# Clearing the row table and loading the first weight pieces inside the first cross attention, with fewer opening fillers

## The diff under test

The clear of x_rows takes its zeros from the end of the arena (a memset by VectorE at the start) and is issued in xa0 after the loads of sequence 10; pieces 0 and 1 are loaded there after sequence 12. A piece's load is issued ahead of the store of the piece two before it. The fillers ahead of xa0 go from 56 to 20. GpSimd's memset of piece_out is gone, and three of its small copies move from between xa0 and sa to the start of ssm.

```diff
--- before.py
+++ after.py
@@ -264,6 +264,7 @@
         ring = [arena[:, i * PIECES * PIECE:(i + 1) * PIECES * PIECE].bitcast(F16).rearrange("p (j n) -> p j n", j=PIECES)
                 for i in range(RING)]
         weight_cols = arena[:, :].bitcast(F16)
+        zeros = arena[:, RING * PIECES * PIECE - ROW:]
         piece_in = sb("piece_in", 2 * PIECE)
         piece_out = sb("piece_out", 4 * PIECE, F16)
         half_before, half_ones = sb("half_before", P, F16), sb("half_ones", P, F16)
@@ -372,7 +373,7 @@
         biases_split, chosen_, h_turned, hid_hi, hid_lo, out_taken = (
             sem(n) for n in ("biases_split", "block_chosen", "block_h_turned", "block_hid_hi", "block_hid_lo", "block_taken"))
         x_stored, prepared, added, hot_ready = (sem(n) for n in ("x_stored", "row_prepared", "rows_added", "hot_ready"))
-        cleared, tables_near, credited = sem("cleared"), sem("tables_near"), sem("credited")
+        cleared, zeroed, tables_near, credited = sem("cleared"), sem("zeroed"), sem("tables_near"), sem("credited")
         dve_chain, pool_chain = sem("dve_chain"), sem("pool_chain")
         dve_passed, pool_passed, act_passed, sp_passed = (sem(e + "_passed") for e in ("dve", "pool", "act", "sp"))
         made = sem("made")
@@ -443,6 +444,14 @@
                     q = slice(r * SEQ, (r + 1) * SEQ)
                     sp.dma_start(mask_i[q, s * KEYS:(s + 1) * KEYS], msrc).then_inc(mask_loaded[s], 16)
                     sp.dma_start(gp[q, s * KEYS:(s + 1) * KEYS], gsrc).then_inc(mask_loaded[s], 16)
+
+            def load_piece(c):
+
+                if c < EXPERTS * PIECES:
+                    if c >= 2:
+                        sp.wait_ge(piece_split, c - 1)
+                    sp.dma_start(piece_in[:, (c % 2) * PIECE:(c % 2 + 1) * PIECE], t["w"][c, :, :])\
+                      .then_inc(piece_loaded[c % 2], 16)
 
             if "xa0" in RUN:
                 for b in range(2):
@@ -460,31 +469,26 @@
                     if 5 <= b < 9:
                         name = ("sa", "ffn", "four", "ssm")[b - 5]
                         sp.dma_start(W[name]["whole"], t[name]).then_inc(loaded[name][0], 16)
+                    if b == 10:
+                        sp.wait_ge(zeroed, 1)
+                        sp.dma_start(x_rows.rearrange("(b p) n -> p b n", p=BLOCK),
+                                     zeros.unsqueeze(1).broadcast_to([BLOCK, BLOCKS, ROW])).then_inc(cleared, 16)
+                    if b == 12:
+                        load_piece(0)
+                        load_piece(1)
             for name in ("xa1", "la", "moe"):
                 sp.dma_start(W[name]["whole"], t[name]).then_inc(loaded[name][0], 16)
 
-            def load_piece(c):
-                if c < EXPERTS * PIECES:
-                    if c >= 2:
-                        sp.wait_ge(piece_split, c - 1)
-                    sp.dma_start(piece_in[:, (c % 2) * PIECE:(c % 2 + 1) * PIECE], t["w"][c, :, :])\
-                      .then_inc(piece_loaded[c % 2], 16)
-
             def pass_piece(c):
 
                 sp.wait_ge(piece_split, c + 1)
+                load_piece(c + 2)
                 sp.dma_start(w_parts[c, :, :], piece_out[:, (c % 2) * 2 * PIECE:(c % 2 + 1) * 2 * PIECE])\
                   .then_inc(piece_stored[c % 2], 16)
-                load_piece(c + 2)
 
             hold(sp, G["xa0"]["c_split"], SEQS)
             for b in range(2):
                 load_context("xa1", b)
-            sp.wait_ge(made, 6)
-            sp.dma_start(x_rows.rearrange("(b p) n -> p b n", p=BLOCK),
-                         piece_out[:, 0:2 * ROW].bitcast(F32).unsqueeze(1).broadcast_to([BLOCK, BLOCKS, ROW])).then_inc(cleared, 16)
-            load_piece(0)
-            load_piece(1)
             for c in range(XA1_PIECES):
                 pass_piece(c)
             for k in range(XA1_STEPS):
@@ -521,6 +525,7 @@
                          x[:, :].rearrange("p (i n) -> p i n", n=D)).then_inc(x_stored, 16)
             sp.dma_start(t["out"][TOKENS:TOKENS + P, :], x[:, 0:D]).then_inc(x_stored, 16)
             hold(sp, G["la"]["xt"], TILES)
+            sp.wait_ge(cleared, 16)
             load_expert(2)
             announce_expert(2)
             sp.wait_ge(scattered, 16 * 2 * TILES)
@@ -971,7 +976,7 @@
                     gate(TILES - 1)
 
             pe.wait_ge(made, 4)
-            keep_warm(56, S)
+            keep_warm(20, S)
             if "xa0" in RUN:
                 cross("xa0")
             if "sa" in RUN:
@@ -1094,7 +1099,7 @@
             w = W["moe"]
 
 
-            pe.wait_ge(made, 8)
+            pe.wait_ge(made, 7)
             keep_warm(20, AB)
             pe.wait_ge(prep_dve, 6)
             chosen = kbuf[:, 128:192]
@@ -1516,8 +1521,6 @@
                     pool.wait_ge(piece_stored[s], 16 * n)
                     pool.sem_inc(pool_passed, 1)
                 both = piece_out[:, s * 2 * PIECE:(s + 1) * 2 * PIECE]
-                if s == 0 and isinstance(n, int) and n == 0:
-                    pool.wait_ge(cleared, 16)
                 src = piece_in[:, s * PIECE:(s + 1) * PIECE]
                 chain.link(pool.tensor_copy(both[:, 0:PIECE], src))
                 pool.tensor_tensor(both[:, PIECE:], src, both[:, 0:PIECE], ALU.subtract).then_inc(piece_split, 1)
@@ -1638,11 +1641,6 @@
 
             if "xa0" in RUN:
                 cross("xa0")
-            pool.wait_ge(*loaded["const"])
-            pool.tensor_copy(half_ident[:, :], ident).then_inc(made, 1)
-            pool.memset(piece_out[:, 0:2 * PIECE], 0.0).then_inc(made, 1)
-            pool.tensor_copy(half_before[:, :], W["const"]["before"]).then_inc(made, 1)
-            pool.tensor_copy(half_ones[:, :], ones[:, :]).then_inc(made, 1)
             if "sa" in RUN:
                 inner("sa")
                 pool.wait_ge(*loaded["xa1"])
@@ -1700,6 +1698,10 @@
                 cross("xa1")
             if "ssm" in RUN:
                 g, r = G["ssm"], G["rope"]
+                pool.wait_ge(*loaded["const"])
+                pool.tensor_copy(half_ident[:, :], ident).then_inc(made, 1)
+                pool.tensor_copy(half_before[:, :], W["const"]["before"]).then_inc(made, 1)
+                pool.tensor_copy(half_ones[:, :], ones[:, :]).then_inc(made, 1)
                 pool.wait_ge(*loaded["la"])
                 hold(pool, G["xa1"]["pv_done"], SEQS)
                 norm1 = W["la"]["norm1"].rearrange("p (n a) -> p n a", a=2)
@@ -1761,6 +1763,7 @@
         @block.vector
         def _(dve):
             chain = Chain(dve, dve_chain)
+            dve.memset(zeros, 0.0).then_inc(zeroed, 1)
             K = W["const"]
 
             def settle():
```

## The program it belongs to

```python
x = x + cross_attention(layernorm(x), ctx, gp, mask, ...)   # xa0: 16 heads, 256 keys, masked, probabilities times gp
x = x + self_attention(layernorm(x), ...)                   # sa
x = x + counted_relu_experts(layernorm(x), ...)             # ffn
x = x + cross_attention(layernorm(x), ctx, ...)             # xa1
x = x + state_space(layernorm(x), ...)                      # ssm
h = x + attention(rms_norm(x, norm1_w), Wq, Wk, Wv, Wo)     # la
x = h + moe(rms_norm(h, norm2_w), router_w, router_b, W1, b1, W2, b2, W3, b3)   # moe: 8 experts, top 2
```

## Baseline

| | |
|---|---|
| time, median of 3 runs | 917.38 us (915.62 to 918.81) |
| profiled execution: time, span | 917.04 us, 915.2 us |
| busy share TensorE, VectorE, ScalarE, GpSimd | 87%, 58%, 47%, 51% |
| x_rows<-piece_out, one issue of 2990 KB, to landing | 12.5 us |
| piece_in<-in_w, 96 issues of 256 KB, median to landing | 2.9 us |
| w_parts<-piece_out, 96 issues of 256 KB, median to landing | 2.0 us |
| span 9.4 to 18.0 (fillers): TensorE busy, granted clock | 8.59 us, 1.00 |
| span 215 to 300 (most of sa): TensorE busy, granted clock | 70.17 us, 0.88 |

### Profiler output for the unedited kernel

How to read it: one execution, slowest core, us unless ns; L and a number is a source line. 1 busy time by engine, 2 the same in 40 slices (tenths; PEclk the granted TensorE clock), 3 DMA queues, 4 the chain that set the end, 5 groups by cost and what they waited for, 6 DMA issues and landing times.

```text
span 915.2 us, 22512 instructions
## 1 busy us (share of the span) xinstructions
PE 796.8 (87%) x7813; PEld 589.1 (64%) x7813; DVE 533.9 (58%) x1448; ACT 428.7 (47%) x1495; POOL 469.0 (51%) x674
## 2 busy tenths in 40 slices
PE   5898998796987988899998868788689999999996
PEld 4776776685875434677776657666565565665664
DVE  3677787564874444688787477689453243332332
ACT  1777777244551442576667212588412333333322
POOL 5656664247666864887775158546735112112112
PEclk9999999997997999999999999999989999999999
DMA  6128321565555221555534420414273285155112
GB/s 215 44 73 268 98 76 44 203 197 173 155 168 165 69 92 58 186 174 161 168 111 155 171 108 1 138 58 131 92 243 112 69 261 169 29 163 173 19 13 24
DMA packets 65613, 115.01 MB, mean 126 GB/s; under 512 B 6368, under 2 KB 22496, under 8 KB 64992
## 3 DMA queue, kind: packets, MB, share of 16 engines
q1 hardware_dynamic: 59120, 106.29, 35.8%
q0 software_dynamic: 4080, 5.15, 3.4%
q10 hardware_dynamic: 2304, 2.13, 0.9%
HBM read 78.99 MB, written 34.55 MB: 124 GB/s over the span
## 4 chain that ended last, share of the span: by engine, by line
PE 59%; DVE 15%; ACT 7%; issue 6%; POOL 5%; DMA 5%; SPq 1%; POOLq 0%; DVEq 0%; another core or an unknown queue 0%; ACTq 0%
PE ps L992 5%; PE ps L673 5%; PE ps L1153 5%; PE ps L1155 4%; PE ps L1154 4%; ACT probs L1328 4%; PE ps L689 3%; PE ps L551 3%; DVE probs L1858 2%; DMA piece_in<-in_w 2%; PE ps L1177 2%; PE ps L713 2%; PE ps L1165 2%; PE ps L1179 2%; PE ps L1178 2%
## 5 line engine op out<-in xcount | busy, mean ns | idle before, releaser
L1757 POOL DMA_INDIRECT out_x<-vbuf,kbuf x23 | 35.9, 1560 | 176.0 <-ACT vbuf L1445 170.1
L1523 POOL TENSOR_TENSOR piece_out<-piece_in,piece_out 128x512 f16<-128x512 f32 x96 | 115.0, 1198 | 7.7
L2331 DVE TENSOR_TENSOR probs<-ps,ctx_t 128x512 f32<-128x512 f32 x46 | 29.6, 686 | 127.1 <-PE ps L1155 127.1
L1522 POOL CAST piece_out<-piece_in 128x512 f16<-128x512 f32 x96 | 62.1, 647 | 39.7 <-DMA piece_in<-in_w 38.9
L673 PE MATMUL ps<-pack_const,probs 128*128 128x128 f32 x512 | 74.3, 277 | 5.1 <-issue 3.6
L551 PE MATMUL ps<-ones 128*128 128x256 f16 x491 | 66.5, 295 | 10.0 <-DMA pack_const<-in_const 9.4
L1153 PE MATMUL ps<-arena,qbuf 128*128 x184 | 70.0, 380 | 1.3 <-ACT qbuf L1438 1.3
L673 PEld LDWEIGHTS ps<-pack_const,probs 128*128 128x128 f32 x512 | 56.8, 140 | 21.5 <-issue 15.6
L1154 PE MATMUL ps<-arena,qbuf 128*128 x184 | 69.7, 379 | 0.0
L1155 PE MATMUL ps<-arena,qbuf 128*128 x184 | 69.7, 379 | 0.0
L1269 ACT ACTIVATE probs<-probs,mx 128x256 f32<-128x256 f32 x128 | 63.1, 498 | 3.5 <-DVE mx L1858 3.5
(11 more groups left out here) (321 smaller groups left out, 2168.0 us busy)
## 6 DMA issues: line engine op xcount, KB each, us to landing
piece_in<-in_w SPq DMA_DIRECT2D x96, 256.0 KB, 2.9
w_parts<-piece_out SPq DMA_DIRECT2D x96, 256.0 KB, 2.0
arena<-w_parts SPq DMA_DIRECT2D x8, 3072.0 KB, 12.9
ctx_t<-in_ctx SPq DMA_DIRECT2D x32, 256.0 KB, 2.9
x_rows<-piece_out SPq DMA_DIRECT2D x1, 2990.0 KB, 12.5
qbuf<-x_rows ACTq DMA_DIRECT2D x16, 130.0 KB, 2.7
arena<-in_ffn SPq DMA_DIRECT2D x1, 2068.0 KB, 9.7
mask_i<-in_mask SPq DMA_DIRECT2D x32, 64.0 KB, 2.7
```

Source lines behind the costliest of these rows:

```text
L1523: pool.tensor_tensor(both[:, PIECE:], src, both[:, 0:PIECE], ALU.subtract).then_inc(piece_split, 1)
```

## A guess before measuring

The prediction named no single bound; it priced waits in the opening, first cross attention and self-attention: 3.9 - 4.3 + 8.3 + 2.0 + 0.6 = 10.5 us gained, so 907 us, range 901 to 912.

## Timing with the edit

About level: a run takes 0.45% less time than it did.

| | before | after |
|---|---|---|
| time, median of 20 runs each | 918.99 us (915.62 to 922.68) | 915.62 us (910.47 to 919.67) |
| ratio after to before | | 0.9955, 95% interval 0.9939 to 0.9972 |
| span of the profiled execution | 915.2 us | 911.3 us |
| first work of VectorE on the queries of xa0 | 23.42 us | 19.32 us (4.10 earlier) |
| last residual sum of xa0 | 174.35 us | 177.63 us (3.28 later) |

The kernel is faster by some 4 us (3.4 between the medians, 4.1 by the ratio), not by the 10 forecast. The rows of the table from VectorE's first work on are one ledger: the start of the same VectorE instruction is taken from both traces, and the difference says how far the changed kernel is ahead at that point (its lead).

A forecast was written before the change was run, and what follows sets the result against it.

The forecast's parts named there:

- Opening, forecast 3.9 us: Start of the kernel: fillers alone hold back the first key product; with 20 it starts at 13.7 us, gain 3.9 us.
- The clear, forecast a loss of 4.3 us: First cross attention: the next mask comes 14 us after the clear's issue, VectorE wants it after 9.7; loss 4.3 us.
- Start of self-attention, forecast 8.3 us: Start of self-attention: nine pieces end near 200 us, before the statistics at 208, so VectorE's whole 8.25 us stand goes.
- Clock given back in self-attention, forecast 2.0 us: Self-attention: TensorE stood too and ran slower afterwards (mean clock 0.88); about 2 us come back.
- Load ahead of the store, forecast 0.6 us: Near the end of self-attention: 0.3 us saved per piece, on the path only once or twice; gain 0.6 us.
- Moved copies, forecast 0 to 0.9 us: State-space stage: the copies moved there cost nothing to 0.9 us.

## Review

### Why the forecast of 907 us was wrong: the clear cost 7.4 us, not 4.3, and the smaller gains did not come

The main cause of the measured outcome: the single 2990 KB clear, put into the queue ahead of the next sequence's masks, takes back 7.4 us of the 12.3 us that the short opening (4.1) and the freed start of self-attention (8.2) bring. With the same clear cut into eight issues in the same stage that loss was gone (a lead of 3.27 us at the stage's first work, 3.42 at its last sum) and the kernel took 908.03 us, ratio 0.990 (0.9862 to 0.9937), against 0.9955 (0.9939 to 0.9972) for the change as it is. With the clear, the first two piece loads and the small copies moved, but the long opening and the old order of load and store kept, it took 917.62 us against 917.79 (ratio 1.000, 0.9973 to 1.0026): no gain can be told for that half of the change as built.

Step by step:

- **Opening, forecast 3.9 us: right in its stage.** 20 fillers took 4.25 us, the first key product started at 13.75 us in place of 17.85, and VectorE was 4.10 us earlier (the forecast's own 18.0 and 13.7 give 4.3, not 3.9). With the fillers alone the lead (how much earlier than in the kernel before the same VectorE work starts) was 4.30 us at the end of the cross attention. Of the whole kernel that change alone was worth 2.3 us (ratio 0.9975, 0.9952 to 0.9998); in its profiled execution, the slowest of the ten, a later stretch ran at a granted clock of 0.79, where it was 1.00 before.
- **The clear, forecast a loss of 4.3 us: the step that failed, a term sized too small.** The forecast took the loss to be VectorE's wait for the late mask and nothing else. The wait itself was right: VectorE went on 14.1 us after the clear's issue (forecast 14), and it stood 4.89 us where it otherwise stands 0.52, which is 4.4 more. Left out was what a stand does to TensorE. It stood 4.62 us behind VectorE, its granted clock was then 0.53 and 0.50 in the next two stretches, to 133 us, and its products came late for VectorE by 1.26 us twice. With 0.5 us more by the end of the stage, that makes 7.4 (a lead of 4.10 turned into a lag of 3.28). Two more traces with the single clear, one with the old order of load and store and one with the long opening as well, lost 7.6 and 8.0 us from just ahead of it to the stage's last sum, where this one lost 7.3. The trace before held the sign of it: the forecast itself claimed a return of clock after a stand in self-attention and did not charge the same price for the new stand.
- **Start of self-attention, forecast 8.3 us: right.** VectorE's stand of 8.25 us for GpSimd's reciprocal root, which came behind the splitting of nine pieces, is gone, and the lead changes by 8.22 us from the last sum of the cross attention to the first normalisation. The nine pieces ended at 205.7 us, and GpSimd then waited 5.26 us for the statistics.
- **Clock given back in self-attention, forecast 2.0 us: too large.** The clock did come back: it was 0.94 from 210 to 295 us of the changed kernel, where it was 0.88 from 215 to 300 us before. But from the first normalisation of the stage to the last the lead grew by 0.2 us (4.94 to 5.13), and by 1.3 more up to the first half of the next stage, ffn (6.39). The slow products after the old stand were real (8 transposes in 1.97 us), but the stage made up for them within a step: the next sums show leads of 5.85 and then 4.98 us. From there to the last normalisation the faster clock bought no lead; which wait took its place was not followed up.
- **Load ahead of the store, forecast 0.6 us: wrong in direction.** The forecast took 0.3 us off each piece and named no row for it. The split needs both transfers, the load of its input and the store that empties its output buffer, and the second of the two lands last whichever it is. With the store behind the load it landed 3.3 us after its issue in place of 2.1, and the turn of a buffer went from about 3.5 to 3.8 us. With the old order put back the kernel took 914.1 us, ratio 0.996 (0.9924 to 0.9997), not to be told from the new order at 0.9955; the interval is some 3 us wide on either side, so a difference of a few us stays open.
- **Moved copies, forecast 0 to 0.9 us: right at nothing.** The lead is 3.61 us at 505 us and 3.63 us at 580 us of the kernel before, on either side of the state-space stage that they were moved to.
- **Not forecast: 2.4 us lost in the expert stage ffn** (a lead of 6.39 us went to 3.97). TensorE stood 2.41 us for a normalised tile, and ran slow after it; timeline of TensorE, the changed kernel and then the one before:

```profile
331.09 0.69 PE L562 MATMUL ps<-pack_const,xn 128*128 128x128 f32 x2 [2.41 <-DVE xn L2126]
331.57 3.30 PE L997 MATMUL ps<-xt_all,arena 128*128 128x512 f32 x4
```

```profile
336.69 0.44 PE L557 MATMUL ps<-pack_const,xn 128*128 128x128 f32 x2 [1.62 <-DVE xn L2123]
336.96 1.88 PE L992 MATMUL ps<-xt_all,arena 128*128 128x512 f32 x4
```

The same four products took 3.30 and 1.88 us. With the stand, 0.8 us longer, that is 2.2 of the 2.4 us. The stand was longer because VectorE's sum ahead of it took 1.55 us in place of 1.01 and its normalisation 0.63 in place of 0.38; why they did is open. The same place in the kernel with the clear cut up, which also loads ahead of the store, and then in the one with the store put back ahead:

```profile
324.98 0.44 PE L566 MATMUL ps<-pack_const,xn 128*128 128x128 f32 x2 [1.91 <-DVE xn L2130]
325.26 2.98 PE L1001 MATMUL ps<-xt_all,arena 128*128 128x512 f32 x4
```

```profile
331.98 0.44 PE L562 MATMUL ps<-pack_const,xn 128*128 128x128 f32 x2 [1.30 <-DVE xn L2126]
332.25 1.88 PE L997 MATMUL ps<-xt_all,arena 128*128 128x512 f32 x4
```

Both traces with the load ahead of the store lost 2 us or more here (2.4 and 2.0), and no trace with the store ahead lost anything: in the kernel before, the one with 20 fillers alone and the two others with the old order the stands are 1.30 to 1.62 us and the four products take 1.88 us. So the new order of load and store may cost some 2 us in this stage. That is not shown: one profiled execution of each kernel carries it, and the times above can't tell the two orders apart.

The ledger of the profiled executions closes: -4.1 + 7.4 - 8.2 - 0.2 - 1.3 + 2.4 + 0.1 (behind ffn) = -3.9 us, which is 911.3 - 915.2.

The queue's order is what the Trainium skill states in "DMA: Bandwidth & Descriptors", section "Queues, rings and completion order": the sync engine owns one ring on each of the DMA engines, and an engine consumes a ring's descriptors in order. The trace agrees: the first mask transfer of 64 KB, issued 0.6 us behind the clear, landed 10.9 us after its issue, about when the clear did (11.4 us after its own). On the clock, the page "TensorE: Matmul & The Clock Gate" of the Trainium skill, section "Part 1: The HAM clock gate", says that the throttled state is the default and activity releases it. The trace agrees: 0.53 of full clock after a stand of 4.62 us, 1.00 ahead of it.

### What to carry to other kernels

A bulk transfer on a queue that also feeds a running pipeline has to be cut to what its next small load can wait: 390 KB at a time, spread over eight sequences, was free here where 2990 KB at once cost 7.4 us. Price a new stand of TensorE by its length and by the slow products behind it, and credit a removed one only up to the next thing that is waited for. Before reordering two transfers, ask whether the reader needs both; here it did, and loading first made it wait 0.3 us longer for each piece.

### What was not expected of the hardware

- Behind the 2990 KB clear (23 rows of 1040 bytes on each of 128 partitions) the issue of the next DMA, a mask of 64 KB, took 4.62 us on the queue's engine in place of 0.47. In the kernel before, the next issue behind the clear took 6.23 us.
- A stand of TensorE of 2.41 us in the middle of ffn was followed by four products in 3.30 us in place of 1.88, and one of 1.91 us, in the kernel with the clear cut up, by four in 2.98 us; one of 1.62 us in the trace before was not followed by slow products.
- The 20 fillers at the start took 4.25 us, 0.213 us each, and 56 took 8.60: the part beyond the first 20 ran at 0.12 us each on the mean (4.35 us for 36). In another trace the same 56 took 7.96 us.
